# Attention scores in fp32 on four row quadrants instead of bf16 stacks, with gate and up transposed, on eight cores

## The edit

- Keys and queries stay in fp32 in SBUF. A group's 16 rows are part of a quadrant of 32 rows; a quadrant holds an even and an odd group. The query tile q_zero has the other group's rows set to zero; in the key tile kT one row of the other group is set to one, so that the negative row maximum, subtracted into that row of the queries, shifts the scores. No stacks, no bf16 parts, no scratch in HBM; the causal mask is a small bf16 product added to the same accumulation.
- A round handles two quadrants (two PSUM banks), and rounds are issued in pairs, so that four products of 32 rows in four row quadrants stand behind each other. There are 20 max rounds and 20 score rounds (before, 24 and 24). The maxima are turned back with four transposes for each of two sections, and one VectorE subtraction of 128x512.
- The context product takes a whole key tile's columns in one instruction for each of four column quadrants.
- Half of the values' projection is moved ahead of the queries' projection, the rest between max rounds.
- Gate and up make the transposed result: the weights' 128x128 blocks are the stationary side, x1T (128 columns) moves. The transposes of the hidden tile and their copies go.
- On the weight tiles 4, 6, ..., 18 an accumulating DMA adds narrow to wide in place of VectorE. The ring of wide and narrow tiles has 4 pairs (before 5).
- The three plans are new.

```diff
-        NPAIR, NSCALE = 5, 3
+        NPAIR, NSCALE = 4, 3
...
-            for part, done in enumerate((part_h, part_m, part_l)):
-                sp.wait_ge(done, 2)
-                for g in range(SEC_G):
-                    k_direct(g, part + 1)
-                k_store(part)
-            for part, done in enumerate((part_h, part_m, part_l)):
-                sp.wait_ge(done, 3)
-                for g in range(SEC_G):
-                    q_direct(g, 3 - part)
-                q_store(part)
...
+            act.wait_ge(k_proj, 1)
+            for h in range(2):
+                act.activation(kT[:, h, 0:512], ps[:, BK_K[0], :], ACT.Identity, bias=lanes[:, 4 + h:5 + h],
+                               scale=lanes[:, 2 + h:3 + h]).then_inc(k_lo, 1)
...
+            def shift(sec):
+
+                dve.wait_ge(max_T, sec + 1)
+                dve.tensor_tensor(q_zero[:, sec, :], q_zero[:, sec, :], ps[:, BK_T, :], ALU.subtract).then_inc(shift_d, 1)
...
+            def products(kind, k, step):
+
+                h, u = round_of(k)
+                bank = banks(kind, k)
+                for a, j in enumerate(quads_of(kind, k)):
+                    rows = slice(ROW * j, ROW * j + ROW)
+                    if kind == "m":
+                        blk, k0, n, col = MAXIMA[u][step]
+                        mm = pe.matmul(ps[:, bank + a, col:col + n], q_zero[rows, h, blk * P:(blk + 1) * P], kT[rows, h, k0:k0 + n],
+                                       start=True, stop=k0 + n < 2 * P * (blk + 1))
+                    else:
+                        kt, col = SCORES[u][step]
+                        n = n_of(kt)
+                        mm = pe.matmul(ps[:, bank + a, col:col + n], kT[rows, h, kt * P:(kt + 1) * P], q_zero[rows, h, QC - n:QC],
+                                       start=True, stop=False)
+                return mm
...
                 for kt, col in SCORES[u]:
                     n = n_of(kt)
+                    for j in range(QUADS):
+                        mm = pe.matmul(ps[ROW * j:ROW * (j + 1), BK_CTX, QC - n:QC], v_ones[:, kt, 2 * j + h, :],
+                                       probs[:, (2 * k + 1 - j // 2) % NPROB, j % 2, col:col + n], start=kt == 0, stop=kt == 4)
...
-                    mm = pe.matmul(ps[:, 2 * (s % 2) + which, 0:w], x1T[:, c, :], w_all[:, n, c0:c0 + w],
-                                   start=c == 0, stop=c == KC - 1)
+                        mm = pe.matmul(ps[:, 2 * (s % 2) + which, j * TOK:(j + 1) * TOK], w_all[:, n, c0 + j * P:c0 + (j + 1) * P],
+                                       x1T[:, c, :], start=c == 0, stop=c == KC - 1)
...
-                if s >= 1:
-                    transpose_hidden(s - 1)
-            transpose_hidden(len(SLABS) - 1)
...
-MERGED = ()
+MERGED = tuple(range(4, 20, 2))
```

More of the change, by code:

```diff
@@ L23 @@
 QC = REP * TOK
-HALF_G = G // 2
-NSEC = 4
-SEC_G = G // NSEC
+QUADS = G // 2
+NSEC = 2
 M = 1792
@@ L101, in build_program @@
[L101 to L104, removed]
+        scales = at("scales_sb", 116, [P, NSCALE, B], F32)
+        NPROB = 6
+        probs = at("probs", 128, [P, NPROB, 2, 512], F32)
+        hid = at("hid", 128, [P, 2, SLAB], F32)
+        hidT = at("hidT", 132, [P, MJ, TOK], F32)
+        v_ones = at("v_ones", 152, [P, KT, G, ROW], F32)
@@ new lines, in build_program @@
+        kT = at("kT", 160, [P, 2, T], F32)
+        q_zero = at("q_zero", 168, [P, 2, QC], F32)
+        x1T = at("x1T", 172, [P, KC, TOK], F32)
+        row_max = at("row_max", 174, [P, NSEC, NBLK, QUADS, ROW], F32)
+        piece_max = at("piece_max", 178, [P, NSEC, 6, QUADS], F32)
+        ident_f = at("ident_f", 178.5, [P, P], F32)
+        lanes = at("lanes", 179, [P, 6], F32)
+        mask_q = at("mask_q", 179.25, [P, P], BF16)
+        mask_k = at("mask_k", 179.5, [P, 2 * P], BF16)
+        xTo = at("xTo_sb", 180, [P, KC, TOK], F32)
@@ new lines, in build_program @@
+        warm = at("warm", 182, [P, 512], BF16)
+        wo = at("wo_sb", 183, [P, KC, D], F32)
+        x1 = at("x1", 191, [P, D], F32)
+        bo = at("bo_sb", 193, [P, D], F32)
+        ctx_raw = at("ctx_raw", 195, [P, REP, TOK], F32)
+        ctx_T = at("ctx_T", 197, [P, KC, TOK], F32)
+        ctx_tok = at("ctx_tok", 199, [P, D // 2], F32)
+        sum_inv = at("sum_inv", 200, [P, REP * QUADS], F32)
+        eps = at("eps", 200.125, [P, 1], F32)
+        ln_stats = at("ln_stats", 200.1875, [P, 6], F32)
@@ L106, in build_program @@
+        ln_mv = at("ln_mv", 200.25, [P, 2], F32)
+        ln_std = at("ln_std", 200.3125, [P, 1], F32)
+        ln_rstd = at("ln_rstd", 200.375, [P, 1], F32)
         ps = nc.alloc_psum_tensor("ps", [P, 8, 512], F32)
-        BK_Q, BK_V = 2, (6, 7)
+        BK_K, BK_Q, BK_V = (4, 5), 7, (6, 7)
         BK_WARM = 3
-        BK_T = BK_MAX = 7
-        BK_CTX = (6, 5)
-        BK_HT = (5, 6)
+        BK_T = 7
+        BK_CTX = 6
         BK_OUT = 4
@@ L157, in weights_done @@
             engine.wait_ge(scaled_d, n + 1)
[L159 to L190, removed]
@@ L193, in build_program, with banks @@
[L193 to L197, removed]
+        UNITS = 5
+        NUNIT = NSEC * UNITS
+        NROUND = 2 * NUNIT
+        AT = {r: n for n, r in enumerate(r for turn in PE_ORDER if turn[0][0] in "ms" for r in turn)}
+        rounds = list(AT)
+        def banks(kind, k):
+            return 2 * (AT[kind, k] % 3)
@@ L199, in n_of, with slot_free_again @@
+        def slot_free_again(engine, kind, k):
+            turn = AT[kind, k] - 3
+            if turn >= 0:
+                was, before = rounds[turn]
+                engine.wait_ge(max_d if was == "m" else exp_d, before + 1)
+        MAXIMA = (((3, 0, 512, 0),), ((3, 512, 512, 0),), ((2, 0, 512, 0),), ((1, 0, 512, 0),), ((0, 0, 256, 0), (2, 512, 256, 256)))
+        SCORES = (((0, 0),), ((1, 0), (7, 448)), ((2, 0), (6, 384)), ((3, 0), (5, 320)), ((4, 0),))
         def n_of(kt):
             return QC - REP * SUB * kt
-        READS = ((1, slice(SEC_G, 2 * SEC_G)), (2, slice(2 * SEC_G, G)))
@@ L203, in build_program, with quads_of, round_of @@
-        STACKS_OF = (0, 1, 2, 2)
+        def quads_of(kind, k):
+            pair = k % 2 if kind == "m" else 1 - k % 2
+            return 2 * pair, 2 * pair + 1
+        def round_of(k):
+            return divmod(k // 2, UNITS)
         @block.sync
@@ L218, in _ @@
             load_codes(2)
[L219 to L222, removed]
+            sp.dma_start(mask_q[:].bitcast(U16), t["masks"][:, 0:P]).then_inc(masks_in, 16)
+            sp.dma_start(mask_k[:].bitcast(U16), t["masks"][:, P:3 * P]).then_inc(masks_in, 16)
@@ L223, in _ @@
             sp.dma_start(ident_f[:], t["ident"]).then_inc(ident_in, 16)
[L225 to L245, removed]
@@ L567, in _ @@
-            steps()
-            negative(NSEC - 1)
+            dve.memset(warm[:], 1.0).then_inc(warm_d, 1)
+            dve.memset(row_max[:], 0.0).then_inc(rm_set, 1)
+            steps()
+            dve.wait_ge(lanes_in, 16)
+            dve.wait_ge(k_proj, 1)
+            for h in range(2):
+                dve.tensor_scalar(kT[:, h, 512:1024], ps[:, BK_K[1], :], lanes[:, 2 + h:3 + h], lanes[:, 4 + h:5 + h],
+                                  ALU.mult, ALU.add).then_inc(k_hi, 1)
+            steps()
@@ new lines, in _, with maxima @@
+            dve.wait_ge(q_proj, 1)
+            dve.wait_ge(q_even, 1)
+            dve.tensor_scalar(q_zero[:, 1, :].rearrange("p (b r i) -> p b r i", r=REP, i=SUB),
+                              ps[:, BK_Q, :].rearrange("p (r b i) -> p b r i", r=REP, i=SUB),
+                              lanes[:, 1:2], None, ALU.mult).then_inc(q_odd, 1)
+            def maxima(k):
+                sec, u = round_of(k)
+                j0, j1 = quads_of("m", k)
+                dve.wait_ge(max_s, k + 1)
+                bank = banks("m", k)
+                if u < 4:
+                    piece = (0, 4, 1, 2)[u]
+                    dve.reduce_max(piece_max[:, sec, piece, j0:j1 + 1], ps[:, bank:bank + 2, :], AX.X).then_inc(max_d, 1)
+                else:
+                    dve.reduce_max(piece_max[:, sec, 3:6:2, j0:j1 + 1].rearrange("p c a -> p a c"),
+                                   ps[:, bank:bank + 2, :].rearrange("p a (c n) -> p a c n", c=2), AX.X).then_inc(max_d, 1)
@@ new lines, in whole_maxima @@
+            def whole_maxima(sec):
+                x = SUMMIT[sec]
+                dve.wait_ge(rm_set, 1)
+                dve.wait_ge(max_d, 2 * UNITS * (sec + 1))
+                dve.tensor_tensor(row_max[:, sec, 0:2, :, x], piece_max[:, sec, 0:2, :], piece_max[:, sec, 4:6, :],
+                                  ALU.max).then_inc(max_all, 1)
+                dve.tensor_copy(row_max[:, sec, 2:4, :, x], piece_max[:, sec, 2:4, :]).then_inc(max_all, 1)
+            def shift(sec):
+                dve.wait_ge(max_T, sec + 1)
+                dve.tensor_tensor(q_zero[:, sec, :], q_zero[:, sec, :], ps[:, BK_T, :], ALU.subtract).then_inc(shift_d, 1)
@@ L570, in normalise @@
```

(109 more changed lines are left out.)

360 lines of the change are left out of this document (89 added, 271 removed).

## What the kernel has to compute

```python
# x: 1 x 1024 x 512; 32 heads of width 16, 8 groups of keys and values (4 heads share one)
q, k, v = heads(x @ Wq), *groups(x @ Wkv)
scores = where(causal, -inf, einsum('bhqd,bhkd->bhqk', q, k))
ctx = einsum('bhqk,bhkd->bhqd', softmax(scores / 4.0), v)
x = layernorm(x + ctx @ Wo + bo)
Wg, Wu, Wd = (NF4_CODE[codes] * absmax for each)      # 1792x512, 1792x512, 512x1792
h = silu(x @ Wg.T) * (x @ Wu.T)
x = layernorm(x + h @ Wd.T)
```

## The kernel as it stood

| | before |
|---|---|
| median of 3 runs | 191.3 us (191.17 to 196.06) |
| profiled execution, span of the slowest core (core 6) | 193.4 us |
| spans of the eight cores in it | 185.5 to 193.4 us |
| TensorE busy | 132.9 us (69%) |
| VectorE busy | 141.1 us (73%) |
| ScalarE busy | 115.6 us (60%) |
| GpSimd busy | 31.2 us (16%) |
| DMA | 32.36 MB, 167 GB/s in the mean |
| granted TensorE clock, mean of the slowest core | 0.746 |

### One profiled run, no edit

How to read it: one execution, slowest core, us unless ns; L and a number is a source line. 1 busy time by engine, 2 the same in 40 slices (tenths; PEclk the granted TensorE clock), 3 DMA queues, 4 the chain that set the end, 5 groups by cost and what they waited for, 6 DMA issues and landing times.

```text
span 193.4 us, 2591 instructions; the slowest of 8 cores (185.5 to 193.4 us)
## 1 busy us (share of the span) xinstructions
PE 132.9 (69%) x1006; PEld 71.8 (37%) x1006; DVE 141.1 (73%) x178; ACT 115.6 (60%) x135; POOL 31.2 (16%) x49
## 2 busy tenths in 40 slices
PE   0196997000093989998999956489999995675640
PEld 0132997000031336565666532133444482122210
DVE  2446679920065687899999997697677699999953
ACT  2827659999100022434999996996787759872000
POOL 2003113270200000121122332033121200221000
PEclk9999888655555555688888886757888888558999
DMA  7899999999936900532605656046164302333001
GB/s 200 253 309 317 289 284 333 364 318 193 348 118 148 190 15 5 183 146 111 218 7 217 219 192 236 9 151 210 73 217 152 140 36 108 112 108 108 0 0 54
DMA packets 10491, 32.36 MB, mean 167 GB/s; under 512 B 1520, under 2 KB 2480, under 8 KB 10256
## 3 DMA queue, kind: packets, MB, share of 16 engines
q0 software_dynamic: 6048, 22.02, 34.3%
q1 hardware_dynamic: 4432, 10.19, 18.6%
HBM read 30.15 MB, written 1.44 MB: 163 GB/s over the span
## 4 chain that ended last, share of the span: by engine, by line
PE 35%; DVE 30%; DMA 15%; SPq 11%; issue 5%; ACT 1%; DVEq 0%
PE ps L785 16%; DMA q_scr<-q_parts 9%; DVE w_all L486 6%; DVE ring L478 6%; SPq L233 5%; PE ps L624 5%; DVE row_max L559 4%; DVE w_all L491 4%; DMA xT_sb<-xT 4%; SPq L230 3%; DVE ring L471 2%; PE ps L664 2%; PE ps L718 2%; DVE ring L474 2%; PE ps L700 2%
## 5 line engine op out<-in xcount | busy, mean ns | idle before, releaser
L331 ACT ACTIVATE ring<-ring 128x1024 f32<-128x1024 f32 x42 | 44.1, 1049 | 13.0 <-DVE ring L471 12.9
L331 ACT ACTIVATE w_all<-w_all 128x1024 f32<-128x1024 int32 (+1 forms) x42 | 43.9, 1046 | 0.0
L417 ACT ACTIVATE probs<-ps 128x1024 f32<-128x1024 f32 (+1 forms) x24 | 19.1, 808 | 34.9 <-PE ps L700 34.5
L559 DVE TENSOR_REDUCE row_max<-ps 128x1 f32<-128x1024 f32 (+2 forms) x24 | 22.4, 947 | 19.8 <-PE ps L670 19.8
L301 POOL DMA_DIRECT2D scales_sb<-scales x21 | 16.7, 805 | 100.0 <-DVE w_all L491 99.6
L785 PE MATMUL ps<-w_all,x1T 128*128 128x512 f32 (+1 forms) x64 | 32.0, 668 | 0.7 <-ACT x1T L440 0.7
L664 PE MATMUL ps<-k_stack,q_stack 111*128 111x512 bf16 (+1 forms) x32 | 13.5, 472 | 23.9 <-DMA q_stack<-q_parts 20.6
L478 DVE TENSOR_TENSOR ring<-ring 128x1024 f32<-128x1024 f32 x21 | 25.6, 1217 | 4.8 <-ACT ring L331 4.8
L486 DVE TENSOR_TENSOR w_all<-ring,w_all 128x1024 f32<-128x1024 f32 x21 | 25.7, 1224 | 2.2 <-ACT w_all L331 0.5
L491 DVE SCALAR_TENSOR_TENSOR w_all<-w_all,scales_sb 128x1024 f32<-128x1024 f32 x21 | 25.6, 1220 | 0.4
L809 PE MATMUL ps<-w_all,hidT 128*128 128x512 f32 x28 | 17.1, 744 | 10.6 <-DVE w_all L491 10.6
(11 more groups left out here) (63 smaller groups left out, 117.1 us busy)
## 6 DMA issues: line engine op xcount, KB each, us to landing
scales_sb<-scales POOLq DMA_DIRECT2D x21, 512.0 KB, 4.5
w_all<-codes POOLq DMA_DIRECT2D x18, 512.0 KB, 6.5
xT_sb<-xT SPq DMA_DIRECT2D x4, 512.0 KB, 9.5
w_all<-codes SPq DMA_DIRECT2D x3, 512.0 KB, 9.9
wq_sb<-wq SPq DMA_DIRECT2D x1, 1024.0 KB, 14.7
wo_sb<-wo POOLq DMA_DIRECT2D x1, 1024.0 KB, 13.2
k_scr<-k_parts SPq DMA_DIRECT2D x3, 256.0 KB
wkv_sb<-wkv SPq DMA_DIRECT2D x1, 512.0 KB, 5.5
```

Source lines behind the costliest of these rows:

```text
L331: act.activation(of, source, ACT.Prelu, bias=b, scale=a, alpha=alpha).then_inc(term_d, 1)
L417: act.activation(probs[:, g % 2, ROUND_AT[i]:ROUND_AT[i] + ROUND_N[i]], ps[:, bank:bank + 2, :].rearrange("p a n -> p (a n)")[:, 0:ROUND_N ...
L559: dve.reduce_max(row_max[:, g, blk:blk + 1], both[:, 0:256 * (blk + 1)], AX.X).then_inc(max_d, 1)
```

## Timing with the edit

Faster: a run takes 14.3% less time than it did.

The changed kernel takes 164.8 us in the median (164.1 to 165.2, 4 runs); the kernel before took 192.6 us beside it. The ratio is 0.857, with a 95% interval of 0.850 to 0.865: faster by 14%, about 28 us. The profiled execution has a span of 163.4 us on its slowest core (core 2), where before had 193.4 on core 6. Some executions run at a lower granted clock on part of the cores and take some per cent longer; the ratios leave them out, the medians do not, and the profiled execution of the kernel before is one of them (its cores 0, 1, 6 and 7 were granted 0.75 to 0.78, cores 2 to 5 were granted 0.81 to 0.84).

What follows compares the result with a forecast made beforehand. The prediction took VectorE's work and idle time to bound the kernel, its weight dequantising setting the pace behind attention. Work of 129 us plus idle 10.8 and 21 gave about 161 us of span, 160 us by the runs' clock, between 150 and 173.

Steps and rivals of the forecast that it cites:

- The step that VectorE's idle time is what can be won: Whole span: VectorE works 141.1 of 193.4 us, so 52 us of idle time can be won; weight dequantising sets the pace.
- VectorE's work at 129 us: VectorE over the span: from 141.1 us, less 9.7 for eight adds and about 2 for small subtractions, net of new writes.
- Idle time in the first 20 us: VectorE at the kernel's start: 10.8 us of idle time were claimed to stay.
- from 36 to 60 us all 14.6 us: VectorE around the wait for the stacks: busy 9.39 of 24 us before; the 14.6 us idle were claimed to go.
- The 21 us set aside for hand-overs, last products and layer norms: Rest of VectorE's idle time: 20 to 25 of 27 us kept, less what a denser plan recovers; 21 in the sum.
- the 23.9 us of waits: TensorE before the first max round: claimed to wait 23.9 us for the stacks.
- its 52 us of idle time: VectorE over the whole span of 193.4 us: the idle time that the prediction said could be won.
- The step that eight adds give 9.7 us: VectorE's weight work: removing eight adds of 1.217 us each was claimed to take off 9.7 us.
- The step that turning gate and up round costs nothing: Gate and up on TensorE: same columns, products of 128 columns at 0.27 us, same price per column, so no cost.
- The step that row quadrants overlap: Attention scores on TensorE: 38,912 columns, 87 us one after another, about 22 us with four quadrants at once.
- The way to the other side: Attention: row quadrants do not overlap, TensorE some 65 us more; with late merges about 195 us. Chance of slower 0.02.

## Afterwards

### Why the prediction was right, and where its sizes were off

**The main cause.** The kernel before built bf16 stacks of keys and queries by DMA, and the first product of the row maxima waited for them until 44 to 54 us, depending on the core (53.3 on the slowest). With fp32 keys and queries in row quadrants it starts at 27 to 30 us. That accounts for some 17 of the 28 us: with the same transfers and their wait put back the changed kernel took 183.5 us in place of 164.8 (9.0% of the time before, 17.5 us), and the kernel before without them took 0.914 of its own time, 16.7 us less. The remaining 10 us are the eight adds that went from VectorE to accumulating DMA (5.1 us: 170.8 us with them back) and the transposed gate and up (5.2 us: 171.1 us with the old orientation). With all three undone the kernel took 195.7 us, 1.2% above the kernel before.

**The step that VectorE's idle time is what can be won** (the span is VectorE's work and its idle time, and the wait for the stacks is most of what can go) was right. The prediction put VectorE's work at 129 us and its idle time at about 32; the trace has 126.4 and 37.0. Idle time in the first 20 us was forecast to stay at 10.8 us and came to 13.7; from 36 to 60 us all 14.6 us were forecast to go, and 3.0 stayed. The 21 us set aside for hand-overs, last products and layer norms came out at 20. The sum was 161 us of span against 163.4. Part of this closeness is luck. Work put 2.6 us too high and idle time 5.2 us too low partly cancel, and so do the next two steps: 9.7 us and nothing were forecast for them, and they gave 5.1 and 5.2. The reading at its start was also off: the 23.9 us of waits that it puts before the first product are 20.6 us there and 3.4 us ten microseconds later, at 63.1. And its 52 us of idle time belong to a core at a low clock; core 3 of the same execution had 48.0.

**The step that eight adds give 9.7 us** had the mechanism right and the size wrong. VectorE's busy time does differ by 9.3 us with and without them, but the time by 5.1 (170.8 us with the adds back, differences good to about 2 us). In the changed kernel the chain of work that ended last runs through ScalarE from 109 to 129 us (busy 17.9 of 20 us from 100 to 120, VectorE 16.3) and then through a merge of 5.6 us; with the adds back it runs through VectorE from 108.7 us on. So only part of VectorE's freed time shortens the kernel, because ScalarE is the next to set the pace. This is read from the two chains; no run made ScalarE faster.

**The step that turning gate and up round costs nothing** was right about the price per product, 28.1 us for 112, so 0.25 us each where 0.27 was forecast, and missed what the order gives: 5.2 us. In the changed kernel the down products of the first slabs run in the time that the transposes of a later slab would otherwise have made TensorE wait (9.55 us in the run with the old orientation). The weights are not later with the old orientation (VectorE's last scaling ends 46.9 us behind the first gate product, in the changed kernel 46.7), but the last down product comes 10.3 us behind them and not 2.6. So the loss is TensorE's, behind its wait. That it is this place in the order, rather than the time of the transposes on TensorE (1.95 us behind the wait), is an inference from the timelines. With the transposes of the fourth slab alone moved behind the down products of the first three, the wait of 8.59 us for the third slab's stayed and the kernel took 171.7 us, so that run does not settle it.

**The step that row quadrants overlap**, with 22 us for all score and max products, was right, its size was not. Timeline of the changed kernel, four fp32 products of 512 columns (eight records) at a time:

```profile
33.96 2.09 PE L543 MATMUL ps<-kT,q_zero 32*128 32x512 f32 x8 [3.29 <-DVE piece_max L415]
...
41.06 1.14 PE L543 MATMUL ps<-kT,q_zero 32*128 32x512 f32 x8 [0.41 <-DVE piece_max L415]
```

At the upper clock level (2.4 GHz, the slice that holds 41.06 us) four such products take 1.14 us; a down product of 512 columns on the full array took 3.60 / 4 = 0.90 us at that level. So four quadrants do 3.2 times the work of one after another, ends included. The Trainium skill, "TensorEngine Tiling (Array Packing)", section "Theoretical Speedup", allows up to 4x where the contraction is 32 rows or fewer; the trace agrees in direction and stays below it. But the groups of score and max products are busy for 20.7 and 20.8 us, 41.5 together, where the prediction had 22 for all. The same four products took 2.09 us at 33.96, where the granted clock is at the lower level (1.2 GHz, 0.50 for 32.5 to 36 us), after 3.3 us in which TensorE waited for VectorE; and the products with few columns cost far more per column, 16 records of 64 columns being busy for 1.8 us and 16 of 512 columns for 4.3. What these 20 us cost in time no run shows, but they are not free, for the chain that ended last passes through both groups (L543 and L548, 10% of the span together, some 17 us):

```profile
DMA w_all<-codes 11%; ACT ring L247 9%; ACT w_all L247 8%; DVE piece_max L415 7%; PE ps L543 5%; ACT probs L318 5%; PE ps L548 5%; PE ps L689 4%; DVE w_all L379 4%; DMA ring<-ring 3%; PE ps L616 3%; DVE w_all L374 3%; DVE piece_max L417 2%; DVE ring L359 2%; DVE ring L362 2%
```

**The way to the other side**, quadrants that do not overlap and merges that land late, did not come: the overlap is there, and VectorE waited only 3.3 us for merges.

### What to carry to other kernels

Look for a wait that holds back every engine at the front of a kernel, and price it by what the busiest engine leaves idle in it: here a wait of 21 to 22 us was worth some 17 us, whichever kernel it was taken from or put into. An operation moved off the busiest engine is worth its full time only if the next engine has room (here 9.3 us of VectorE's time gave 5.1); measure the second busiest before counting. Before two profiles are subtracted, compare the granted clocks of their cores: here 3 to 4 of the 12.4 us in the last stage were one core's clock. When an orientation is changed to save transposes, look at what stood behind them in the in-order queue, not at their own cost.

### What the runs showed of the hardware

**An accumulating transfer within SBUF cost about twice the DMA time of a load.** The software queue of the changed kernel and then of the kernel with the eight adds back (packets, MB, share of the 16 engines' span):

```profile
q0 software_dynamic: 7200, 26.22, 55.5%
```

```profile
q0 software_dynamic: 6048, 22.02, 39.2%
```

The eight merges are 4.20 MB and 55.5% of 163.4 less 39.2% of 168.5, so 24.6 us of all 16 engines, if the loads cost the same in both: 3.1 us for each 0.52 MB. Against the same 66.1 us for the loads, the three other runs with the merges and different delays give 20 to 31 us, so the figure is rough. The 22.02 MB of loads took 66.1 us, 1.6 us for the same bytes. From issue to landing a merge took 6.5 us in the median, between 5.4 and 10.1 late in the kernel. Whether it is the accumulation or the source in SBUF that costs was not tried.

**A GpSimd memset stopped VectorE's clips.** In the kernel before without stack transfers, GpSimd clears the stacks at the start (timeline of GpSimd):

```profile
1.67 6.92 POOL L293 MEMSET k_stack<- 96x8192 bf16 x1
8.54 4.05 POOL L294 MEMSET q_stack<- 96x4096 bf16 x1
```

and VectorE's first two clips, 0.69 us each elsewhere, took 4.00 and 4.07 us, each ending about half a microsecond after the memset that it overlapped:

```profile
5.14 4.00 DVE L455 TENSOR_SCALAR ring<-w_all 128x1024 f32<-128x1024 int32 x1 [3.73 <-DMA w_all<-codes]
9.07 4.07 DVE L458 TENSOR_SCALAR ring<-w_all 128x1024 f32<-128x1024 int32 x1
```

The Trainium skill, "SBUF — State Buffer", section "Who interferes with whom", has VectorE's two-port modes and GpSimd take one pair of ports as an exclusive lock, with the loser blocked for the whole instruction. The trace agrees: the second clip ended at 13.14 us, the second memset at 12.59. It makes the 16.7 us of that run, if anything, a low value.
